# Routed layers of a five-part transformer kernel: the turn of the rows moved to the head of each step, and two attention loops written out

## The chip, the cores and the metric

The kernel runs on one core of a Trainium2 chip. The metric is the device time of one execution in microseconds (us), the median of several runs. The engines are named as in the profile: PE is TensorE (PEld its weight loads), DVE VectorE, ACT ScalarE, POOL GpSimd, SP the engine that only issues DMAs. Each engine works through its own list of instructions in order, and the engines wait for one another with semaphores.

## What is computed

2048 rows of 128 numbers, `x`, go through six layers, each added to `x`:

```python
x = x + 0.5 * L0_ffn(layernorm(x))    # F0: 8 experts, the best 2 of each row, and a shared one; all computed
x = x + L0_attn(layernorm(x))         # A0: causal attention, 16 heads, 8 sequences of 256 rows
x = x + 0.5 * L0_ffn(layernorm(x))    # F0 again
x = x + 0.5 * L1_ffn(layernorm(x))    # F1: 8 experts, each row goes to one of them
x = x + L1_attn(layernorm(x))         # A1: attention in windows of 64 rows
x = x + 0.5 * L1_ffn(layernorm(x))    # F1 again

# L1_ffn, for the expert i of a row
h = x @ w1[i] + b1[i]                 # 128 -> 1024
a, g = split(h)                       # 512 and 512
y = (a * sigmoid(g)) @ w2[i] + b2[i]  # 512 -> 128
```

## The kernel before, in words

The order of the work of every engine is written out by hand. `x` stays on the chip, in the tile `residual`. The six phases are F0, A0, F0, F1, A1, F1.

**A routed layer (F1).** Each row is written to a list of its expert in DRAM (`xs_dram`). The lists are cut into tiles of 128 rows, NS = 23 "slots" for the worst case, each with its expert's number in `eid`. `slot_tiles` walks t = -3 to 23 and calls in each step t the tasks of the engine in the order of a list, each with its distance `ahead` from t. Two buffers (`par`) serve each stage. For a slot i the stages are:

- SP `load` (ahead 3): fetches 128 rows from `xs_dram` into `xg`. It waits until slot i-2's rows are turned (`trx`) and its row numbers are read (`idu`).
- PE `turn_rows` (ahead 2, L1817): one transpose of the rows into PSUM bank `par`, after the load has landed.
- ACT `high` (ahead 2, L876) and DVE `low` (ahead 2, L1352 and L1354): split the turned rows into a high and a low part, `xgh` and `xgl`; the second instruction of `low` makes the row numbers `idu`.
- PE `up` (ahead 1, L1828 to L1830): six products of 512 columns, after `xl`.
- ACT `gate` (ahead 1, L882): the sigmoid. DVE `hidden` (ahead 1, L1361): the product with it.
- PE `turn_hidden` (ahead 0, L1838): four transposes. ACT `turned` (ahead 0, L889): their copy.
- PE `down` (ahead -1, L1847): four fp32 products, eight records in the trace. DVE `result` (ahead -1, L1369). POOL `put` (L674, in the last layer L669): an indirect DMA of the result.

In a step t before the change PE does up(t+1), turn_hidden(t), turn_rows(t+2), down(t-1); ACT does gate(t+1), turned(t), high(t+2); DVE does hidden(t+1), low(t+2), result(t-1). `up`, `down` and `result` first read the expert's number from `eid` into a register. In the first routed layer DVE also prepares attention weights at t = 4 and 8 (L915, L917, L922) and ACT at t = 6 (L710).

**An attention layer (A0, A1).** `sequences` calls `step` for t = -3 to 8 (eight sequences, NB = 8) on PE, ACT, DVE and POOL. The steps 1 to 4 are a hardware loop: `Fori` with two passes over a body of two steps, with waits and some addresses made from the loop's register. The other steps are written out. The backward branch has the line L386 in the trace. L1723 (the value product) is issued once in a step of PE, for sequence t+1.

Of the kernel before, what the change touches and what calls it, by code (L numbers as in the profile page):

```python
# [22 lines left out]
NB = 8  # L23
# [35 lines left out]
class Chain:  # L59
# [5 lines left out]
    def step(self, ins):  # L65
        self.n += 1
        ins.then_inc(self.sem, 1)
# [9 lines left out]
def macaron(nc, d, out, phases=("F0", "A0", "F0", "F1", "A1", "F1")):  # L77
    ctx = ExitStack()
    with ctx:
# [283 lines left out]
        def slot_tiles(tasks, other={}):  # L363

            for t in range(-3, NS + 1):
                for task, ahead in tasks:
                    if 0 <= t + ahead < NS:
                        task(t + ahead, (t + ahead) % 2, (t + ahead) // 2, t + ahead < 2)  # L370
                if t in other:
                    other[t]()

        def sequences(eng, step, then=None):

            def at(t):
                return lambda ahead: (t + ahead, (t + ahead) % 2) if 0 <= t + ahead < NB else None

            lo, pairs = 1, (NB - 4) // 2
            for t in range(-3, lo):
                step(at(t))
                if t == -3 and then:
                    then()
            with eng.Fori(0, pairs) as r:  # L386
                for u in range(2):
                    step(lambda ahead, u=u: (r * 2 + (lo + u + ahead), (lo + u + ahead) % 2))
            for t in range(lo + 2 * pairs, NB + 1):
                step(at(t))  # L390

        block = ctx.enter_context(nc.Block())

# [92 lines left out]
        def _(pool):  # L486
# [55 lines left out]
            for n, kind in enumerate(phases):  # L542
# [82 lines left out]
                elif kind[0] == "A":  # L625
# [4 lines left out]
                    def step(item):  # L630
# [8 lines left out]
                        for r in range(NR):  # L639
                            if r == NR // 2 and far:  # L640
                                rstd_of(s, far[0], slice(0, 2))
                            if now:
# [6 lines left out]
                                if is_last(now) and n in feeds:  # L649
                                    if 3 <= r < 6:  # L650
                                        rstd_of(ph[feeds[n]], 4 * nth[feeds[n]] + r - 3, slice((r - 3) * CH, (r - 2) * CH))
                                    if r == NR - 1:
                                        scatter(feeds[n], 0)

                    sequences(pool, step)
                else:
                    if m:
# [26 lines left out]
        def _(act):  # L684
# [22 lines left out]
            def attention_weights(n):  # L707

                act.wait_ge(setup["wsc"], 2 * attn.index(n) + 2)
                act.activation(wqkh[:], wqkf, ACT.Copy).then_inc(setup["wh"], 1)  # L710
                if attn.index(n) == 0:
                    act.wait_ge(ld["addw"], 16)
                    act.activation(addw[:], addf, ACT.Copy).then_inc(setup["ah"], 1)
# [15 lines left out]
            for n, kind in enumerate(phases):  # L729
# [57 lines left out]
                elif kind[0] == "A":  # L787
# [35 lines left out]
                    def step(item):  # L823
# [39 lines left out]
                        if nxt:  # L863
                            exponentials(*nxt, 0)
                            exponentials(*nxt, 1)

                    sequences(act, step)
                else:
                    turned_rows_kept(n, 3)
# [21 lines left out]
                    other = {}  # L891
                    if n in ready_in and n + 1 < len(phases):
                        other = {6: lambda: attention_weights(ready_in[n])}
                    slot_tiles([(gate, 1), (turned, 0), (high, 2)], other)


        @block.vector
        def _(dve):
# [10 lines left out]
            def attention_weights_scaled(n):  # L909

                a = int(phases[n][1])
                dve.wait_ge(ld["const"], 16 * len(LOADS["const"]))
                dve.wait_ge(ld["wqk"], 16 * (attn.index(n) + 1))
                dve.wait_ge(ld["lqk"], 16 * (attn.index(n) + 1))
                dve.tensor_tensor(wqkf, wqkf, lastf[a], ALU.subtract).then_inc(setup["wsc"], 1)  # L915
                dve.wait_ge(setup["wsc"], 2 * attn.index(n) + 1)
                dve.tensor_scalar(wqkf[:, 0, :], wqkf[:, 0, :], HD ** -0.5, None, ALU.mult).then_inc(setup["wsc"], 1)  # L917

            def attention_weights_low(n):

                dve.wait_ge(setup["wh"], attn.index(n) + 1)
                dve.tensor_tensor(wqkl[:], wqkf, wqkh[:].bitcast(F32), ALU.subtract).then_inc(setup["wl"], 1)  # L922
# [77 lines left out]
            for n, kind in enumerate(phases):  # L1000
# [150 lines left out]
                elif kind[0] == "A":  # L1151
# [151 lines left out]
                    def rest_of_layer():  # L1303
# [3 lines left out]
                        for c in range(1, 4):  # L1307
                            add_back(before, c)

                    sequences(dve, step, rest_of_layer if phases[n - 1] == "F1" else None)  # L1310
                else:
                    dve.wait_ge(ld["f1"], 16 * len(LOADS["f1"]))
# [61 lines left out]
                    other = {}  # L1374
                    if n in ready_in and n + 1 < len(phases):
                        other = {4: lambda: attention_weights_scaled(ready_in[n]),
                                 8: lambda: attention_weights_low(ready_in[n])}
                    slot_tiles([(hidden, 1), (low, 2), (result, -1)], other)
                    if n != LAST:
                        dve.wait_ge(s["back0"], 16 * (m + 1))  # L1380
                        add_back(s, 0)
# [3 lines left out]
        def _(pe):  # L1385
# [55 lines left out]
            for n, kind in enumerate(phases):  # L1441
# [348 lines left out]
                else:  # L1790
# [57 lines left out]
                                            v2_[:, bass.ds(e * HID + q * P, P)], start=q == 0, stop=q == 3)  # L1848
                        ins.then_inc(s["dn"], 1)

                    slot_tiles([(up, 1), (turn_hidden, 0), (turn_rows, 2), (down, -1)])

# [105 lines left out]
```

## Time and profile before

| | |
|---|---|
| median of 3 runs | 899.9 us (899.48 to 900.55) |
| the profiled execution | 892.43 us |
| its span, first to last instruction | 890.6 us |
| PE, busy | 751.6 us, 84% of the span |
| DVE, busy | 523.7 us, 59% |
| POOL, busy | 398.5 us, 45% |
| ACT, busy | 395.5 us, 44% |
| chain that ended last | PE 64%, DVE 16%, issue 8%, ACT 7% |

All times in the rows are from the start of the span. The first F1 layer has its slot steps from about 464 to 551 us, A1 lies between about 556 and 770 us, the last F1 layer has its slot steps from about 796 to 882 us; A0 is between about 117 and 323 us. "busy" of PE is modelled: matmuls are pipelined, and a record of a product of 512 columns is longer than the distance to the next. "idle before" in brackets is the time for which the engine sat idle before an instruction and, after the arrow, what ended it; "issue" is a wait for nothing that the profile shows.

### The profile page before, as it was taken

The numbers are of one execution on the slowest core, as the hardware profiler recorded it, in microseconds if no ns is written. First come the engines' busy times: TensorE is split into PE (matmuls) and PEld (weight loads), VectorE is DVE, ScalarE is ACT, GpSimd is POOL, SyncE is SP. The second block draws the span as 40 slices with busy tenths as digits, with TensorE's granted clock in tenths as the row PEclk, the third lists the DMA queues.
The fourth block names the chain that finished last, engine by engine and source line by source line (L and its number), as shares of the span: only waits on it lengthen the run. The fifth ranks groups of instructions, "written<-read, shape, count | busy, mean of one in ns | idle before, by whom it ended". The sixth has DMA issues, their size and how long they took to land.

```text
span 890.6 us, 21924 instructions
## 1 busy us (share of the span) xinstructions
PE 751.6 (84%) x8080; PEld 582.3 (65%) x8080; DVE 523.7 (59%) x1506; ACT 395.5 (44%) x740; POOL 398.5 (45%) x369
## 2 busy tenths in 40 slices
PE   3999968999999969899738895699979999538984
PEld 3887855666666648788626774477757777427774
DVE  6788866777776437888723432666646556423341
ACT  4445424777777634444213432265545554013331
POOL 3542142666666737246531322144434455422444
PEclk9999986999999858999958998799979996559998
DMA  8211930000000011100011111000000000112221
GB/s 285 83 49 49 374 102 1 3 1 3 0 0 2 1 73 48 48 24 13 28 66 28 40 40 57 16 2 3 3 4 2 3 3 2 71 33 30 35 35 11
DMA packets 20225, 37.21 MB, mean 42 GB/s; under 512 B 5033, under 2 KB 15026, under 8 KB 19618
## 3 DMA queue, kind: packets, MB, share of 16 engines
q1 hardware_dynamic: 14464, 29.44, 9.9%
q0 software_dynamic: 5072, 4.68, 2.6%
q10 hardware_dynamic: 594, 1.78, 0.5%
q8 instruction: 65, 1.06, 0.5%
q14 instruction: 30, 0.25, 0.1%
HBM read 30.16 MB, written 14.63 MB: 50 GB/s over the span
## 4 chain that ended last, share of the span: by engine, by line
PE 64%; DVE 16%; issue 8%; ACT 7%; DMA 2%; POOL 1%; POOLq 0%; DVEq 0%; SPq 0%; ACTq 0%
PE PS L1588 6%; PE PS L1488 5%; PE PS L1390 5%; PE PS L1391 4%; PE PS L1392 4%; PE PS L1595 4%; PE PS L1828 4%; DVE big L1361 3%; PE PS L1679 3%; PE PS L1675 3%; PE PS L1617 3%; ACT big L882 3%; PE PS L1830 3%; PE PS L1829 3%; PE PS L1623 2%
## 5 line engine op out<-in xcount | busy, mean ns | idle before, releaser
L647 POOL TENSOR_TENSOR big<-stage,big 128x512 f16<-128x512 f32 x160 | 183.8, 1165 | 132.1 <-ACT stage L821 132.0
L817 ACT ACTIVATE big<-PS 128x512 f16<-128x512 f32 x160 | 96.2, 601 | 38.2 <-PE PS L1652 23.8
L1217 DVE TENSOR_REDUCE mpad<-PS 128x4 f16<-128x512 f32 x96 | 66.7, 697 | 69.5 <-PE PS L1623 56.9
L821 ACT ACTIVATE stage<-PS 128x512 f32<-128x512 f32 x160 | 96.6, 604 | 2.9 <-POOL big L647 2.9
L1588 PE MATMUL PS<-masksb,identb 128*128 128x512 bf16 x256 | 90.5, 400 | 4.6 <-ACT stage L821 1.6
L1488 PE MATMUL PS<-w,big 128*128 128x128 f32 x576 | 80.2, 283 | 11.8 <-DVE big L1113 11.5
L1488 PEld LDWEIGHTS PS<-w,big 128*128 128x128 f32 x576 | 72.4, 193 | 21.6 <-DVE big L1113 16.4
L803 ACT ACTIVATE stage<-PS 128x512 f16<-128x512 f32 x64 | 38.8, 607 | 106.4 <-PE PS L1392 57.2
L1075 DVE SCALAR_TENSOR_TENSOR residual<-PS,cw,residual 128x128 f32<-128x128 f32 x288 | 80.5, 342 | 4.5 <-PE PS L1488 4.5
L764 ACT ACTIVATE big<-PS,b 128x512 f32<-128x512 f32 x72 | 49.3, 684 | 68.3 <-PE PS L1392 68.2
L1361 DVE TENSOR_TENSOR big<-PS,big 128x512 f32<-128x512 f32 x46 | 31.8, 691 | 81.0 <-ACT big L882 81.0
L493 POOL TENSOR_TENSOR rstd<-ve,halfpow 128x4 f32<-128x4 f32 (+1 forms) x32 | 28.1, 878 | 109.0 <-DVE ve L1187 63.5
L882 ACT ACTIVATE big<-PS 128x512 f32<-128x512 f32 x46 | 27.5, 597 | 102.1 <-PE PS L1830 102.1
L1113 DVE SCALAR_TENSOR_TENSOR big<-PS,b,big 128x512 f32<-128x512 f32 x72 | 53.8, 747 | 31.3 <-ACT big L764 30.6
L669 POOL DMA_INDIRECT out_x<-att,idu x23 | 35.9, 1561 | 57.1 <-DVE att L1369 56.1
L1217 DVE TENSOR_REDUCE mtmp<-PS 128x4 f32<-128x512 f32 x64 | 43.6, 691 | 28.5 <-PE PS L1617 28.4
L1828 PE MATMUL PS<-v1h,xgh 128*128 x92 | 42.9, 466 | 20.4 <-DVE xgl L1352 20.4
L1595 PE MATMUL PS<-masksb,identb 128*128 128x224 bf16 x304 | 54.0, 276 | 0.0
L674 POOL DMA_INDIRECT yt_dram<-att,idu x23 | 22.5, 979 | 70.2 <-DVE att L1369 70.2
L1390 PE MATMUL PS<-xTh,wqkh 128*128 128x256 f32 x128 | 45.8, 358 | 8.6 <-issue 4.7
L1847 PE MATMUL PS<-v,big 128*128 x368 | 49.0, 276 | 1.9 <-DVE att L1369 1.4
L1847 PEld LDWEIGHTS PS<-v,big 128*128 128x128 f32 x368 | 44.7, 192 | 2.8 <-issue 2.8
(251 smaller groups left out, 1797.4 us busy)
## 6 DMA issues: line engine op xcount, KB each, us to landing
xs_dram<-in_c_zero SPq DMA_DIRECT2D x8, 1032.0 KB, 20.7
stage<-in_w SPq DMA_DIRECT2D x8, 512.0 KB, 3.5
last_row<-in_w_last SPq DMA_DIRECT2D x8, 512.0 KB, 3.5
q<-xs_dram SPq DMA_DIRECT2D x46, 64.5 KB
v<-in_w SPq DMA_DIRECT2D x1, 2048.0 KB, 8.2
big<-in_wqk SPq DMA_DIRECT2D x2, 512.0 KB, 5.3
out_x<-residual SPq DMA_DIRECT2D x1, 1024.0 KB, 4.0
stage<-in_w ACTq DMA_DIRECT2D x1, 896.0 KB, 9.1
```

Source lines behind the costliest of these rows:

```text
L647: pool.tensor_tensor(prob16[1][:, at_r, :, :], prob[:, r % 2, :, :], prob16[0][:, at_r, :, :], ALU.subtract).then_inc(s["pl"], 1)
L817: act.activation(prob16[0][:, (NR * par + r) % 8, :, :], sc, ACT.Exp)
L821: act.activation(prob[:, r % 2, :, :], sc, ACT.Exp).then_inc(s["pf"], 1)
L1075: dve.scalar_tensor_tensor(out=X[:, tile, :], in0=PS[:, 6 + k % 2, t * P:(t + 1) * P], scalar=cw[:, tile, EXPERT[q]:EXPERT[q] + 1], in1=X[ ...
L1217: dve.tensor_reduce(dst, PS[:, r % 2, :].rearrange("p (g k) -> p g k", g=G), AX.X, ALU.max, negate=True).then_inc(s["mx"], 1)
L1361: dve.tensor_tensor(hid[:, par, :], PS[:, 2 + par, :], act_s[:, par, :], ALU.mult).then_inc(s["h"], 1)
L1390: pe.matmul(out_, wh, xh, start=True, stop=False)
L1488: ins = pe.matmul(PS[:, 6 + k % 2, t * P:(t + 1) * P], hid[:, k % 2, t * P:(t + 1) * P], w2[:, EXPERT[q], :], start=True, stop=True)
L1588: pe.matmul(PS[:, bank, :].rearrange("p (g k) -> p g k", g=G), identb[:], masksb[:, which, :].unsqueeze(1).broadcast_to([P, G, P]), start= ...
L1595: pe.matmul(PS[:, 7, 2 * H * (HD + 1):], identb[:], masksb[:].rearrange("p a c -> p (a c)")[:, 0:512 - 2 * H * (HD + 1)], start=True, stop ...
L1828: pe.matmul(o, xgh[:, par, :], vh[:, bass.ds(at, HID)], start=True, stop=False)
L1847: ins = pe.matmul(PS[:, 7, 0:P], hT[:, par, q * P:(q + 1) * P], v2_[:, bass.ds(e * HID + q * P, P)], start=q == 0, stop=q == 3)
```

## The change

In the two routed layers `turn_rows` on PE, `high` on ACT and `low` on DVE stand first in each step, ahead of `up`, `gate` and `hidden`. Distances, waits and buffers are the same. In both attention layers the loop is gone: all twelve steps are written out, on the four engines that have the loop; where a wait's value is then zero or negative it falls away.

```diff
-            lo, pairs = 1, (NB - 4) // 2
-            for t in range(-3, lo):
+            for t in range(-3, NB + 1):
                 step(at(t))
                 if t == -3 and then:
                     then()
-            with eng.Fori(0, pairs) as r:
-                for u in range(2):
-                    step(lambda ahead, u=u: (r * 2 + (lo + u + ahead), (lo + u + ahead) % 2))
-            for t in range(lo + 2 * pairs, NB + 1):
-                step(at(t))
...
-                    slot_tiles([(gate, 1), (turned, 0), (high, 2)], other)
+                    slot_tiles([(high, 2), (gate, 1), (turned, 0)], other)
...
-                    slot_tiles([(hidden, 1), (low, 2), (result, -1)], other)
+                    slot_tiles([(low, 2), (hidden, 1), (result, -1)], other)
...
-                    slot_tiles([(up, 1), (turn_hidden, 0), (turn_rows, 2), (down, -1)])
+                    slot_tiles([(turn_rows, 2), (up, 1), (turn_hidden, 0), (down, -1)])
```

## Rows read from the trace of the kernel before

**Rows 1.** The page, 40 slices: the granted TensorE clock in tenths.
```profile
PEclk9999986999999858999958998799979996559998
```
**Rows 2.** Busy time by stretch, steady slot steps of the two routed layers (columns in each row).
```profile
477.60:542.50 64.90, 58.62 (x361) 49.33 (x361) 28.63 (x80) 24.79 (x58) 18.68 (x19) 1.00 0.13 39
809.10:874.00 64.90, 58.63 (x361) 49.31 (x361) 25.96 (x76) 23.86 (x57) 29.67 (x19) 1.00 0.24 34
```
**Rows 3.** The chain that ended last, one slot step: start, length, what.
```profile
503.25 0.61 ACT big L882
...
503.88 0.69 DVE big L1361
504.57 0.27 DVE xgl L1352
504.84 0.14 issue
```
**Rows 4.** Timeline of PE's weight loads, the same step: start, length, engine, line.
```profile
504.98 0.19 PEld L1828 LDWEIGHTS PS<-v1h,xgh 128*128 128x128 f32 x1 [0.52 <-issue]
...
506.23 0.59 PEld L1838 LDWEIGHTS PS<-ident,big 128*128 128x128 f32 x4
506.79 0.14 PEld L1817 LDWEIGHTS PS<-ident,q 128*128 128x128 f32 x1
506.89 0.97 PEld L1847 LDWEIGHTS PS<-v,big 128*128 128x128 f32 x8
508.38 0.19 PEld L1828 LDWEIGHTS PS<-v1h,xgh 128*128 128x128 f32 x1 [0.52 <-issue]
```
**Rows 5.** Timeline of DVE, the row numbers and the result of this step.
```profile
504.75 0.21 DVE L1354 SCALAR_TENSOR_TENSOR idu<-q,valid,restm 128x1 uint32<-128x1 f32 x1
505.51 0.29 DVE L1369 SCALAR_TENSOR_TENSOR att<-PS,b_all 128x128 f32<-128x128 f32 x1 [0.56 <-issue]
```
**Rows 6.** Timeline of PE in the first F0, the first products of two units.
```profile
78.01 0.48 PE L1390 MATMUL PS<-v1h,w1h 128*128 128x512 f32 x1
...
80.75 0.48 PE L1390 MATMUL PS<-v1h,w1h 128*128 128x512 f32 x1
```
**Rows 7.** Timeline of PE, the first slot steps of the first routed layer.
```profile
463.18 0.45 PE L1817 MATMUL PS<-ident,q 128*128 128x128 f32 x1 [6.91 <-DMA q<-xs_dram]
...
464.52 0.29 PEld L1828 LDWEIGHTS PS<-v1h,xgh 128*128 128x128 f32 x1 [1.18 <-issue]
...
466.82 0.22 PEld L1817 LDWEIGHTS PS<-ident,q 128*128 128x128 f32 x1
...
477.63 0.19 PEld L1828 LDWEIGHTS PS<-v1h,xgh 128*128 128x128 f32 x1 [0.52 <-issue]
```
**Rows 8.** Timeline of SP: the issues of the first two loads of rows.
```profile
461.28 1.92 SPq L457 DMA_DIRECT2D q<-xs_dram  x2
```
**Rows 9.** Timeline of POOL: the last result put away.
```profile
882.39 1.56 POOL L669 DMA_INDIRECT out_x<-att,idu  x1 [0.30 <-issue]
```
**Rows 10.** Timeline of DVE at t = 4: attention weights between slot steps.
```profile
488.49 1.21 DVE L915 TENSOR_TENSOR big<-big,stage 128x1024 f32<-128x1024 f32 x1
```
**Rows 11.** PE's four branches (ns, min/median/max), and what PE did after the longest.
```profile
L386 PEldq COMPARE_BRANCH  x4: 83/161/4832, 215.5 to 698.6; - x4
...
652.01 0.57 PE L1390 MATMUL PS<-xTh,wqkh 128*128 128x256 f32 x1 [4.66 <-issue]
```
**Rows 12.** Busy time by stretch: three steps of A1, from one L1723 to the next.
```profile
629.15:657.19 28.04, 23.38 (x403) 17.40 (x403) 13.73 (x28) 11.69 (x23) 10.77 (x11) 0.88 0.02 3
657.19:680.75 23.56, 22.84 (x404) 17.09 (x403) 13.52 (x28) 12.64 (x26) 10.33 (x10) 0.93 0.01 3
680.75:702.67 21.92, 21.20 (x403) 15.80 (x403) 13.54 (x28) 11.89 (x25) 10.57 (x11) 1.00 0.01 2
```
**Rows 13.** DMA queues in two stretches: all packets of 216:260, q8's of 647:653.
```profile
DMA packets 1, 0.01 MB, mean 0 GB/s; under 512 B 0, under 2 KB 0, under 8 KB 0
...
q8 instruction: 3, 0.05, 5.4%
```
Columns of the stretches in rows 2 and 12: start and end, length in us; busy us (and instructions) of PE, PEld, DVE, ACT and POOL; granted TensorE clock; busy share of the DMA engines; GB/s.

## The prediction

> **What bounds the kernel now.** I read the page first: PE is the busiest engine with 84% of the span, but an average over six phases says little. So I went to the chain of work that ended last, and from it to the two places that the diff touches.
>
> The routed layers come first. In the steady slot steps the period is 3.40 us (first product's load at 504.98, the next at 508.38 [rows 4]); over 19 steps it is 64.9 / 19 = 3.42, the same in both layers, and the clock is at its upper level, 2.4 GHz, throughout [rows 2]. PE isn't the bound there: before every slot's products its weight loads sit idle for 0.52 us [rows 4]. The chain shows why [rows 3]: the products of slot t+1 end, then gate (0.61), hidden (0.69), low (0.27) and 0.14 until PE starts again; with 1.67 for the products themselves and two gaps of 0.02 that is 3.42. But gate and hidden of slot t+1 have nothing to do with low, which serves slot t+2. Low is in this chain only because it stands behind hidden in DVE's list (and high behind gate and turned in ACT's). It is a circle made by order, not by data.
>
> Then the loop. Of PE's four backward branches three are short and one takes 4.83 us, and PE idles for 4.66 us after it [rows 11]. In A1 the step with it lasts 28.04 us and the next 23.56, where an undisturbed one lasts 21.92; the granted clock, 1.00 in the undisturbed step, is 0.88 and 0.93 in these two [rows 12]: the clock fell to 1.2 GHz after the pause and came back in the second.
>
> **Part 1: the new order in the routed layers.** No instruction is added or removed; three move forward on their engines.
>
> PE: turn_rows(t+2) now comes ahead of up(t+1). Up(t+1) needs low(t+1), and that was made from the turn at the head of the step before. Time from a turn to its xl: the turn's load to the end of its product 0.4, high 0.3, low 0.3, the start on PE 0.14, so some 1.15 us after the head of a step, against a whole step available. The wait is gone with 1.6 us to spare. What is late next? PE itself. By the rows of its loads [rows 4]: six products 506.23 - 504.98 = 1.25, four transposes 0.56, the turn 0.10, eight loads of down 0.97 of which the last overlaps the next by 0.08, so 0.89. Sum 2.80 us. A second source is F0, where PE runs the same products, four transposes and eight down records without a pause: 80.75 - 78.01 = 2.74 [rows 6], and with the turn 2.84. I take 2.82.
>
> Is another circle longer than 2.82? From the first product's load, gate starts at 1.68, hidden ends at 3.00; turn_hidden of that slot is due at 2.82 + 1.25 = 4.07: 1.0 to spare. Turned ends about 2.8, down needs it at 4.6. Result waits for down and for the read of the expert's number, which now starts only after hidden is issued; in the present order it starts 0.95 before result, behind low [rows 5]. So result starts near 2.31 + 0.97 = 3.3 and ends at 3.6; down of the next slot wants it at 4.6. Low of slot t+3, queued behind result, then starts near 3.6 instead of 3.5, with 2 us of room before its products. POOL needs 1.56 + 0.30 = 1.86 us for a put [rows 9], less than 2.82. SP: a load of slot i+2 starts 0.2 us after idu of slot i, and a load takes 1.9 us from issue to the turn (461.28 to 463.18 [rows 7, 8]). Both moved forward with the turn: 1.35 + 1.9 = 3.3 us after the head of a step, due two steps later, at 5.6. Room 2.3 us.
>
> So each steady interval goes from 3.42 to 2.82: 0.60 us, times 19 intervals in each layer, 2 x 11.4 = 22.7 us.
>
> The first steps run at 1.2 GHz: the six products' loads take 2.30 us (464.52 to 466.82) instead of 1.25 [rows 4, 7]. From the first products to those of slot 3 it is 13.1 us now (464.52 to 477.63 [rows 7]). After: up(0) stands behind turn_rows(1). The second load is issued at about 462.85 (the two issues end at 463.20 [rows 8]), lands 1.9 later, so up(0) starts some 0.4 later than now. Then slot 0's products and a turn, 2.8 at half clock; slot 1's with four transposes, 3.6; slot 2's with down as well, partly after the clock is back, 3.5. Sum 10.3 against 13.1: 2.7 gained, in each layer. Bounds: 1.5 if the clock comes back one step later, 3.5 if one earlier.
>
> Against it: at t = 4 of the first routed layer DVE spends 1.21 us and a second, shorter instruction on attention weights between two slot steps [rows 10]. Now DVE's slack hides it (the period stays 3.42). With 2.82 low would be ready about 5.8 after its step's head against 5.6: 0.2 to 0.3 lost, once. The tail after the last products (down, result, put) has no turns in it and stays.
>
> Part 1: 22.7 + 5.4 - 0.3 = 27.8 us. Ends: steady period 2.80 gives 28.6, 2.90 gives 24.8.
>
> **Part 2: the loops written out.** A0 and A1 each get two more steps of code and lose two branches per engine. On DVE, ACT and POOL no branch lies on the chain for more than a tenth of a us. In A0 it is hidden on PE: the median of the four is 0.16 us [rows 11], and during the second pass, 216 to 260 us, one single packet of instructions was fetched by all engines together, so PE found the body where it was [rows 13]. In A1 the branch at 647 us is followed by three fetches of PE's instructions in 6 us [rows 13]: the body was no longer there. Written out, there is no jump, and nothing to refetch. Gain: (28.04 - 21.92) + (23.56 - 21.92) = 7.8 us, of which 4.7 is the pause and 3.1 the low clock and the restart [rows 11, 12]. Ends: 4.7 if the clock falls there for another reason anyway, 8.5 with the loop's register work gone. A0: 0, ends -0.5 and +0.5. Does straight code have a cost of its own? The stretch 680.75 to 702.67 runs out of the loop into the steps written out behind it, whose blocks are fetched for the first time, and it takes the same 21.92 with PE busy for all but 0.7 us [rows 12]. I take 0.
>
> What the skill says of this: the Trainium skill, "Runtime: NRT & Kernel Launch", section "Instruction fetch mechanics", holds that fetching runs ahead in sequence, that crossing a block is mostly hidden, and that a taken branch to a target outside the present window of two pages stalls. In A1 the trace agrees (4.83 us). Read strictly it would have A0's branch stall too; that is rival (f). A0's single packet speaks against it.
>
> **The sum.** 27.8 + 7.8 = 35.6 us. Made against the profiled execution: its span goes from 890.6 to 855.0, its time from 892.4 to 856.8. The median of the runs lies 7.5 us above the profiled time before; I carry the same offset: 899.9 - 35.6 = 864.3 us.
>
> **The rivals.**
> (a) The routed steps find another bound near 3.05 us: PE's sequencer reads two registers in each step and issues 38 PE instructions (2 x 361 / 19 [rows 2]), and now nothing lets it catch up while PE waits. For it: the period is so regular that any small wait appears in every step. Against it: the register reads are done while down's loads are still running. Time: 0.23 x 38 = 8.7 more, 873.
> (b) The written-out A1 gives little: the clock falls there all the same, or PE waits for blocks of straight code now and then (14 or so more blocks). Time: 864.3 + 3 to 8, about 869.
> (c) The moved instructions let the chip's clock behave better: a denser start brings 2.4 GHz back earlier in each F1, and the low stretch at A1's end (the digits 6, 5 and 5 of slices 34 to 36 [rows 1]) is shorter. Time: 855 to 859.
> (d) Slower: turn_rows at the head of a step makes a late load of rows stop the products of the slot before, which now only wait for their own. Place: PE before L1817. Price: half of what a load takes beyond 4.3 us (two periods less the 1.35 to its issue), in each of some 41 steps. It decides from a period of 3.42 + 7.8 / 41 = 3.61 on, that is loads of 5.9 us or more; at 6.5 us the period is 3.93 and the kernel at 899.9 - 7.8 + 41 x 0.51 = 913. Against it: 1.9 us in the one load that PE waited for; for it: only that indirect writes share the DMA engines, whose busy share is 0.24 in the last layer [rows 2].
> (e) The order changes nothing (the idle 0.52 is PE's own restart after down, not low's wait): then only part 2 stays, 892. The chain names low, and low ends 0.14 before each restart, so this has little.
> (f) A0's second pass pays for its branch as well, and writing it out gives there what it gives in A1: another 7.8, for 856.5. Against it: one packet in 44 us [rows 13], where A1 fetches three in 6 us after its branch.
>
> **How the numbers follow.** Forecast 0.65, (a) 0.10, (b) 0.09, (c) 0.08, (d) 0.03, (e) 0.03, (f) 0.02. Two runs of this kernel can be told apart from about 0.2%, 1.8 us. Faster by more than that: all but (d) and a part of (e), 0.96; same 0.01; slower 0.03. The range runs from 858 (steady period 2.80, good clock, and a part of c) to 873 (a and b inside).
>
> **What would show it.** In the changed trace: steady L1828 to L1828 of 2.82 and no idle before it; PEld's "issue" idle of 0.52 gone; L1352 early, during the products; the chain in these stretches PE alone; no branch of L386; A1's steps all at 21.9 with the clock at 1.00; A0's unchanged at 22.3. Wrong if L1817 waits for a DMA in the steady steps, if L1828 shows "issue" with low long done, or if A1 has a pause elsewhere.

## The result, and the profile after

| | before | after |
|---|---|---|
| median of the runs | 899.7 us (896.7 to 900.6) | 858.7 us (855.9 to 865.9) |
| ratio | | 0.956, 95% interval 0.950 to 0.963 |
| the profiled execution / its span | 892.4 / 890.6 us | 858.5 / 856.7 us |
| median in the later comparison, side by side on another chip | 893.5 us | 858.9 us |
| ratio there | | 0.962, 95% interval 0.957 to 0.967 |

The forecast was 864.3 us, between 858 and 873. From profile to profile the kernel lost 33.9 us where I had 35.6, and on the second chip 34.6 from median to median. On the first chip the runs of before lay 7 us above their own profile and those of after didn't; that offset, which I had carried over, is the difference between 864 and 859. The ratios leave out executions that lie more than 1.5% above the fastest of their kernel; the medians and ranges hold all of them.

In the steady slot steps the profile shows what the steps called for. Busy time by stretch, the changed kernel, from the products of slot 3 to those of slot 22 in both layers (columns as in [rows 2]):

```profile
476.43:531.02 54.59, 54.33 (x362) 47.90 (x361) 28.46 (x80) 26.68 (x58) 18.61 (x19) 1.00 0.15 44
786.33:840.04 53.71, 53.71 (x361) 47.80 (x361) 25.98 (x76) 25.68 (x57) 28.75 (x19) 1.00 0.28 40
```

19 intervals in 64.9 us have become 19 in 54.6 and 53.7, that is 2.87 and 2.83 each, and in the second layer PE is busy for the whole of it. The chain that ended last, one slot step of the changed kernel, against [rows 3]:

```profile
501.30 0.44 PE PS L1832 x4
501.73 0.89 PE PS L1841 x8
502.62 0.11 PE PS L1811
502.73 0.24 PE PS L1822
```

ACT and DVE have left the chain; the turn (L1811) costs its 0.11 and the products (L1822) start behind it with no idle time. DVE in the same step, its timeline:

```profile
501.96 0.69 DVE L1355 TENSOR_TENSOR big<-PS,big 128x512 f32<-128x512 f32 x1 [1.29 <-ACT big L876]
502.79 0.29 DVE L1363 SCALAR_TENSOR_TENSOR att<-PS,b_all 128x128 f32<-128x128 f32 x1
503.08 0.29 DVE L1346 TENSOR_TENSOR xgl<-PS,xgh 128x128 fp32r<-128x128 f32 x1
```

Low (L1346) runs 0.6 us after the head of the step at 502.46, for products that come a whole step later, at 505.3.

In A1 all steps in the middle are alike. Busy time by stretch, from one value product to the next (L1723 in [rows 12]), two steps in the middle of the changed kernel:

```profile
617.11:638.95 21.84, 21.20 (x403) 15.79 (x403) 13.47 (x28) 11.84 (x25) 10.57 (x11) 1.00 0.01 2
638.95:660.79 21.84, 21.20 (x403) 15.79 (x403) 13.47 (x28) 11.84 (x25) 10.57 (x11) 1.00 0.01 3
```

The steps of 28.04 and 23.56 us are gone, and an undisturbed step is 0.08 us shorter than in the loop.

The page's row of the clock, against [rows 1]:

```profile
PEclk9999986999999955999995999699999998557998
```

The 5s at A0's end (slices 15 and 16, where before has a 5 and an 8) and those at A1's end are still there; the low stretch at A0's end is even a little longer. This row is where the rest of the story lies.

### The profile page after: what moved, and what is told of

The parts are those of the page before. It is cut to its first block, busy times and chain, and to the rows that moved or that the text cites. A ratio compares the mean times of both kernels' runs of the same rounds, so it can differ in the third digit from the quotient of the medians.

```text
span 856.7 us, 21302 instructions
## 1 busy us (share of the span) xinstructions
PE 741.1 (87%) x8080; PEld 577.9 (67%) x8080; DVE 523.0 (61%) x1506; ACT 398.5 (47%) x740; POOL 398.6 (47%) x369
## 3 DMA queue, kind: packets, MB, share of 16 engines
q1 hardware_dynamic: 14464, 29.44, 10.3%
## 4 chain that ended last, share of the span: by engine, by line
PE 71%; DVE 12%; issue 7%; ACT 3%; DMA 3%; POOL 1%; SPq 1%; POOLq 0%; DVEq 0%; ACTq 0%
PE PS L1582 7%; PE PS L1482 6%; PE PS L1384 5%; PE PS L1841 4%; PE PS L1589 4%; PE PS L1385 4%; PE PS L1386 4%; PE PS L1673 4%; PE PS L1669 3%; PE PS L1611 3%; PE PS L1822 3%; PE PS L1824 3%; PE PS L1823 2%; PE PS L1617 2%; PE PS L1832 2%
## 5 line engine op out<-in xcount | busy, mean ns | idle before, releaser
L1482 PEld LDWEIGHTS PS<-w,big 128*128 128x128 f32 x576 | 72.6, 194 | 19.7 <-DVE big L1107 16.2
L1107 DVE SCALAR_TENSOR_TENSOR big<-PS,b,big 128x512 f32<-128x512 f32 x72 | 53.8, 748 | 30.9 <-ACT big L758 30.6
L1355 DVE TENSOR_TENSOR big<-PS,big 128x512 f32<-128x512 f32 x46 | 31.8, 692 | 60.8 <-ACT big L876 60.8
L500 POOL TENSOR_TENSOR v1l<-stage,v1h 128x1024 fp32r<-128x1024 f32 x8 | 19.0, 2372 | 52.7 <-ACT v1h L712 52.7
## 6 DMA issues: line engine op xcount, KB each, us to landing
q<-xs_dram SPq DMA_DIRECT2D x46, 64.5 KB, 1.8
```

The costliest lines, as they stand in the source:

```text
L1107: dve.scalar_tensor_tensor(out=hid[:, k % 2, :], in0=PS[:, 3 + 2 * (k % 2), :], scalar=b1[:, EXPERT[q], 1:2], in1=act_s[:, k % 2, :], op0= ...
L1482: ins = pe.matmul(PS[:, 6 + k % 2, t * P:(t + 1) * P], hid[:, k % 2, t * P:(t + 1) * P], w2[:, EXPERT[q], :], start=True, stop=True)
```

## The experiments

**The order alone, and the written-out loops alone.** The first has three lists changed and keeps the loops; the second is its complement.

```diff
-                    slot_tiles([(gate, 1), (turned, 0), (high, 2)], other)
+                    slot_tiles([(high, 2), (gate, 1), (turned, 0)], other)
...
-                    slot_tiles([(hidden, 1), (low, 2), (result, -1)], other)
+                    slot_tiles([(low, 2), (hidden, 1), (result, -1)], other)
...
-                    slot_tiles([(up, 1), (turn_hidden, 0), (turn_rows, 2), (down, -1)])
+                    slot_tiles([(turn_rows, 2), (up, 1), (turn_hidden, 0), (down, -1)])
```

> The kernel before with the new order in the routed layers alone; the attention loops stay. My theory: the order accounts for 27.8 us of the forecast (two layers of 19 steady intervals 0.6 us shorter, 2.7 us in the first steps of each, less 0.3), so some 872 us beside 899.7, steady intervals of 2.83 us, and the backward branch of A1 still takes 4.8 us on PE, with steps near 28 and 23.5 us. Rival: most of the 41 us came from the written-out steps, because the loops cost more in the timed runs than in the one profiled; then this kernel is at 880 or above.

> The changed kernel with the old order in the routed layers; only the loops are written out. My theory: 7.8 us less than the kernel before, all from A1, so about 892, with steady slot intervals of 3.42 us. Rival (the loops cost more in timed runs than in the profile): 13 us less or more, 887 or below.

Measured beside 893.8 us for the kernel before (19 executions): the order alone took 856.1, 861.4, 871.2 and 876.4 us, too wide for a close comparison (it was timed again, below), with steady intervals of 2.83; the loops written out alone 894.0 us, ratio 0.998 with the interval 0.995 to 1.002. In the slot steps the order does what was forecast. The writing out doesn't: 7.8 us were expected and none can be seen.

Its profile shows where they went. The execution profiled was one of the slowest, 899.6 us, so only stretches are compared here, not the whole. The kernel with the loops alone written out, two stretches: a step in the middle of A1, and A1's end up to the first products of the last layer:

```profile
658.58:680.42 21.84, 21.20 (x403) 15.79 (x403) 13.46 (x28) 11.84 (x25) 10.57 (x11) 1.00 0.01 3
723.39:803.20 79.81, 56.50 (x720) 41.21 (x719) 32.73 (x136) 18.63 (x37) 35.32 (x34) 0.54 0.09 29
```

The same two in the kernel before are the steps of [rows 12] and this stretch:

```profile
723.80:796.30 72.50, 48.65 (x719) 36.71 (x718) 33.75 (x136) 18.42 (x37) 35.45 (x34) 0.63 0.09 32
```

A1's steps are the 7.9 us shorter that they should be. But behind them the same 719 or 720 matmuls and their surroundings take 79.81 us instead of 72.50, with a mean clock of 0.54 instead of 0.63. Cut finer, in the kernel with the loops written out alone:

```profile
723.39:729.70 6.31, 6.31 (x118) 4.56 (x118) 3.44 (x5) 4.84 (x11) 4.39 (x4) 0.99 0.01 3
729.70:768.00 38.30, 38.30 (x489) 27.16 (x489) 16.73 (x63) 11.93 (x23) 14.37 (x13) 0.50 0.01 2
```

and in the kernel before:

```profile
723.80:742.50 18.70, 18.21 (x380) 12.73 (x379) 10.60 (x18) 9.62 (x20) 8.80 (x8) 1.00 0.01 3
742.50:768.00 25.50, 23.42 (x298) 18.68 (x298) 14.42 (x71) 6.99 (x14) 11.11 (x11) 0.50 0.01 1
```

In both, TensorE goes down to 1.2 GHz near A1's end. In the one it does so 6.3 us after the last value product, in the other 18.7 us after it, in the middle of work that keeps PE busy for all of the time. The 12.4 us of work between are done at half speed. Of the 12.4 us that this adds, 7.3 are left at the first products of the last layer; PE has idle time before them (it is busy for 7.0 of the last 28.3 us in the kernel before), and that takes up the rest. 7.9 us gained, 7.3 lost. The 7.2 us by which this whole execution is longer than the profiled one of before are something else: they arise before the routed layers, whose first products start at 472.1 us instead of 464.5, after one more low stretch, from 163.0 to 176.7 us.

It isn't so in every execution. The ten timed executions of the kernel with the loops written out alone lie in three groups, by their mean granted clock: three at 887.1 to 887.5 us (0.898), five at 893.5 to 894.9 (0.887 to 0.888), two at 899.6 (0.882). The first group has 6 us less than the median of the kernel before, and it is the smaller part.

**Only A1 written out**, A0 keeps its loop:

```diff
+            lo, pairs = 1, (NB - 4) // 2 if looped else 0
...
+            if pairs:
+                with eng.Fori(0, pairs) as r:
...
-                    sequences(pe, step)
+                    sequences(pe, step, looped=kind == "A0")
```

> The kernel before with the loop of A1 alone written out; A0 keeps its loop, and the routed layers the old order. My theory: A0's loop costs nothing, so this is as fast as the kernel with both written out, about 892, and PE's first backward branch in A0 takes 0.2 us. Rival: A0's loop too pays in the timed runs; then this kernel is slower than the one with both written out by 3 to 8 us.

Measured: 894.7 us, ratio 0.996 (0.992 to 1.000), beside 894.0 with both written out. A0's loop costs nothing that can be seen: its two branches on PE take 242 and 76 ns in this kernel, and rival (f) of the prediction is out. This profile, of a median execution, too has the early fall of the clock:

```profile
718.30:798.37 80.07, 56.50 (x720) 41.21 (x719) 32.76 (x136) 18.64 (x37) 35.35 (x34) 0.54 0.09 29
```

**The kernel before, once more.**

> The kernel before, unchanged, profiled a second time. The first profiled execution (892.4 us) was 7.3 us below the median of the timed ones (899.7). If that is spread between executions, in the granted clock, this profile lies anywhere between 892 and 901 and its stretches at 1.2 GHz differ in length. If a branch is slow in some executions only, A0's branch at about 215 us takes several us here and A0's step with it is longer than 22.3.

The execution took 894.9 us, with steps of 27.85 and 23.63 in A1 and the branch at 4.67 us. The same stretch at A1's end has the mean clock 0.64 (0.63 in the first profile), so the early fall isn't in it. A0's branch is short again, 0.24 us. The difference to the first profile, 2.5 us of span, arises by the routed layers:

```profile
117.00:463.00 346.00, 307.52 (x3313) 229.44 (x3311) 234.49 (x668) 179.78 (x326) 192.95 (x181) 0.88 0.06 21
```

against 304.44 us of PE and a clock of 0.90 in the same stretch of the first profile. So the difference between these two executions is the clock's, as one theory of the expectation had it. Set against this profile, the one with A1 alone written out shows the exchange whole: A1 takes 145.5 us instead of 153.5 from its first to its last value product, the stretch behind it 80.1 instead of 72.4, and the spans are 892.9 and 893.1 us.

**Which of the three lists matters.** Three variants of the changed kernel, each with a part of the old order: PE's new order alone, ACT's and DVE's alone, and all but DVE's.

> The changed kernel with the old order on ACT and DVE (high behind gate and turned, low behind hidden); only PE turns the rows first. My theory: the circle products, gate, hidden, low stands in DVE's list and stays, so the steady interval between the products of two slots is 3.42 us as before, with PE idle 0.4 to 0.5 us in each. Rival (the turn on PE is what mattered): 2.83 us.

> The changed kernel with the old order on PE (turn_rows behind turn_hidden); ACT and DVE have high and low first. My theory, from the rows of the kernel before: the turn's product ends 2.18 us after the first product's load, then high 0.28, low 0.29, three starts of 0.04 and 0.14 on PE: an interval of 2.97 us, so most of the gain without touching PE. Rival: high now makes gate wait for the turn, hidden comes late and the interval is 3.4 us or more.

> The changed kernel with the old order on DVE alone (low behind hidden). My theory: DVE's list alone holds the circle of 3.42 us, so the interval stays at 3.42. Rival (ACT's queue was the cause): 2.83.

Measured intervals between the products of two slots: 3.42, 2.99 and 3.36 us (forecast 3.42, 2.97 and 3.42). PE's weight loads in the first, with PE's new order and the old one elsewhere:

```profile
522.41 0.14 PEld L1811 LDWEIGHTS PS<-ident,q 128*128 128x128 f32 x1
523.12 0.19 PEld L1822 LDWEIGHTS PS<-v1h,xgh 128*128 128x128 f32 x1 [0.56 <-issue]
```

The turn is early and the products wait as they did, because low comes when it came. In the second, with ACT and DVE changed alone, there is no such wait:

```profile
522.86 0.14 PEld L1811 LDWEIGHTS PS<-ident,q 128*128 128x128 f32 x1
522.97 0.97 PEld L1841 LDWEIGHTS PS<-v,big 128*128 128x128 f32 x8
524.03 0.19 PEld L1822 LDWEIGHTS PS<-v1h,xgh 128*128 128x128 f32 x1
```

The turn ends, high and low follow at once, and down's eight loads cover all but 0.1 us of them. So DVE's and ACT's lists hold 0.43 of the 0.59 us, and PE's move brings the last 0.16 on top, and nothing by itself. With DVE's list old and the others new the interval is 3.36: the chain still runs from the products over gate and hidden to low, so PE's and ACT's moves without DVE's bring 0.06. These three were one execution each; most of their intervals agree within 0.03 us, their whole times (902.9, 879.1 and 890.8 us) carry the clock's spread.

The last of the three shows what that spread can do. A1 is written out in it as in the changed kernel, and yet one of its middle steps takes 31.15 us instead of 21.84, because the clock is low for 23.6 us of it while PE is busy all the time:

```profile
606.40:637.55 31.15, 31.15 (x403) 22.37 (x403) 13.09 (x27) 11.56 (x23) 10.52 (x11) 0.62 0.01 2
613.10:636.70 23.60, 23.60 (x275) 16.95 (x274) 9.11 (x19) 6.90 (x13) 8.25 (x9) 0.50 0.01 2
```

**Why one branch takes 4.7 us and three don't.** A0's loop body on PE is shorter than A1's. Making it as long, with filling products that nobody reads:

```diff
-FILL = {"A0": 2, "A1": 3}
+FILL = {"A0": 10, "A1": 3}
```

> The kernel before with its loops, and 10 instead of 2 filling products per round in A0 (their result is used by nobody), so that A0's loop body on PE is as long as A1's (some 80 products and 80 weight loads more in each step). My theory: the backward branch takes 4.8 us in A1 because its body no longer fits where PE's instructions are kept, so A0's first backward branch now takes 4 to 5 us as well, with fetches of instructions behind it. Rival: what makes A1's branch slow is something else in A1, and A0's stays at 0.2 us.

The kernel takes 945.2 us, since each A0 step is now 29.86 us long. What counts is this, PE's rows, first a step of A0, then one of A1, then the four branches:

```profile
212.64:242.50 29.86, 29.56 (x409) 23.20 (x409) 16.44 (x33) 16.20 (x33) 15.07 (x15) 1.00 0.01 2
688.51:710.41 21.90, 21.25 (x403) 15.78 (x403) 13.54 (x28) 11.88 (x25) 10.50 (x11) 1.00 0.01 3
```

```profile
L386 PEldq COMPARE_BRANCH  x4: 76/147/223, 238.3 to 750.2; - x4
```

A0's body has 409 products and 409 loads in a step, more than A1's 403, and its backward branch takes 0.22 us. And A1's branch, whose code wasn't touched, takes 0.22 us too, and its step is 21.90 instead of 28. My theory of the length is wrong. What A1's branch costs hangs on something that 160 more instructions per step in A0 change: perhaps where A1's body lies in the code. That is a guess; no run moved the body by itself, and this is one execution. In the four profiles whose A1 code stands where it stood (two of before, two with the order alone) the branch takes 4.39 to 4.83 us each time. The Trainium skill, "Runtime: NRT & Kernel Launch", section "Instruction fetch mechanics", has a taken branch stall where its target is outside a window of two pages; the slow branch agrees with that. But the same section says that "there's no instruction cache that benefits from spatial locality", and here two bodies of more than 800 products and loads per step, two steps each, were run a second time with a branch of 0.22 us; where the two disagree, the measurement decides.

**The whole change against the order alone**, side by side and with more executions, and two attempts at a better kernel:

> The changed kernel, timed side by side with the kernel that has the new order alone. My theory by now: writing the loops out takes a pause of 4.8 us out of A1, but in most executions the TensorE clock then falls to 1.2 GHz some 12 us earlier at A1's end and stays low 20 us longer, which costs 7 us; so this kernel's executions fall in two groups, near 857 and near 865, and its median lies within 4 us of the kernel with the order alone. Rival (writing out brings its 7.9 us in full): the median is 6 to 9 us below that kernel.

> The new order alone, the loops kept. My theory: about 864 in the median, 26 to 30 us below the kernel before, steady intervals of 2.83 us. Rival (writing out is worth its 7.9 us): 866 or more, that is 7 us or more above the changed kernel.

| | median us | lowest to highest | ratio to before (893.5) |
|---|---|---|---|
| the change | 858.9 | 852.6 to 865.2 | 0.962 (0.957 to 0.967) |
| the order alone | 862.8 | 858.2 to 870.0 | 0.967 (0.962 to 0.971) |

The change is 3.9 us ahead of the order alone, about half of what the loops cost in the profile, between the two forecasts (within 4, and 6 to 9); the two intervals overlap, so that it is ahead at all isn't shown. The two groups of executions that I expected near 857 and 865 are not there either: the six lie at 852.6, 857.2, 857.4, 860.4, 864.5 and 865.2. At the same mean granted clock the change does come out ahead: 852.6 us against 858.2 at 0.910, 860.4 against 863.8 at 0.899, single executions each. What these executions look like at A1's end, from the last value product to the first products of the last layer, in the profiles of the two:

```profile
707.90:776.39 68.49, 42.42 (x721) 31.83 (x720) 35.01 (x137) 17.99 (x38) 35.45 (x34) 0.73 0.10 34
```

for the change, and within 0.1 us the same length for the order alone (707.86 to 776.38). This time neither has the early fall. Over all profiles of the study, the stretch is 79.8 to 80.4 us in four of eight kernels or executions with A1 written out and otherwise unchanged there, and 68.5 to 73.5 in the other four; with the loop it was 68.5 to 72.6 in all five. Five aren't enough to call the loop safe. Nor is it the pause, with its 10 us of low clock in mid-A1, that keeps the clock up at the end: the kernel with A0's longer loop has no pause in A1 and no early fall (72.6 us), and neither have the two profiles of the change. The four early falls have something else in common: all are in kernels that keep an old list somewhere in the routed layers. The three profiles with A1 written out and the whole new order (two of the change, one of the next experiment) took 68.5 to 73.5 us. So what the writing out is worth may depend on what runs before it; why was not found.

**Two losses at the slots' start, mended.**

```diff
-                        other = {6: lambda: attention_weights(ready_in[n])}
+                        other = {-3: lambda: attention_weights(ready_in[n])}
...
-                        other = {4: lambda: attention_weights_scaled(ready_in[n]),
-                                 8: lambda: attention_weights_low(ready_in[n])}
+                        other = {-3: lambda: attention_weights(ready_in[n])}
...
+                    e_first = pe.value_load(eid[0:1, 0:1], min_val=0, max_val=E - 1)
...
-                        e = pe.value_load(eid[0:1, i:i + 1], min_val=0, max_val=E - 1)
+                        e = pe.value_load(eid[0:1, i:i + 1], min_val=0, max_val=E - 1) if i else e_first
```

> The changed kernel with two losses of its first slot steps mended: the attention weights of the first routed layer are prepared at t = -3, where DVE and ACT wait for the rows, and PE reads the first slot's expert number before the slots begin, not behind the wait for the second load. My theory: the longer intervals of the first routed layer (3.29 and 3.15 beside 2.83) are gone, 0.9 us, and the products of slot 0 start 0.5 to 0.8 us earlier in each layer; together 1.9 to 2.5 us less, 0.25% of the time. Rival: the preparation delays the first split of rows, and nothing is gained.

In the profile the later start of slot 0 goes, and the longer intervals are fewer. PE's first turns and products of the first routed layer, the changed kernel:

```profile
465.72 0.45 PE L1811 MATMUL PS<-ident,q 128*128 128x128 f32 x1 [6.95 <-DMA q<-xs_dram]
467.27 0.48 PE L1811 MATMUL PS<-ident,q 128*128 128x128 f32 x1 [1.10 <-DMA q<-xs_dram]
468.28 0.79 PE L1822 MATMUL PS<-v1h,xgh 128*128 x1 [0.53 <-issue]
```

and this one:

```profile
465.05 0.47 PE L1810 MATMUL PS<-ident,q 128*128 128x128 f32 x1 [1.16 <-DMA q<-xs_dram]
465.18 0.77 PE L1823 MATMUL PS<-v1h,xgh 128*128 x1
```

From the second turn to the products it is 0.13 us instead of 1.01. In the last layer, where PE's early read is the only edit, it is 0.27 instead of 0.77. From slot 3 to slot 22 the first layer takes 53.8 us instead of 54.6, but that isn't owed to the moved weights: the order alone has them in their old place and takes 53.7 (below). From the first turn to the products of slot 22 the two layers together are 2.3 us shorter than in the first profile of the change and 1.3 shorter than in its later one. The time: 859.4 us (853.3 to 870.9), ratio 0.959 (0.953 to 0.965), beside 858.9 for the change. One or two us gained in the profile can't be told apart in the runs.

**More filling products at the attention layers' ends.**

```diff
-                        for _ in range(FILL[kind]):
+                        for _ in range(FILL[kind] + (TAIL_FILL[kind] if i >= NB - 2 else 0)):
```

> The changed kernel with more filling products (their result is used by nobody) in the last two steps with scores of each attention layer: 5 instead of 2 per round in A0, 7 instead of 3 in A1. They cost PE some 0.09 us each at full clock, 5 to 8 us in all if nothing hides them. Theory: the clock falls at A0's and A1's end (41 and 61 us at 1.2 GHz in the changed kernel's profile) because PE's work thins out there; denser work keeps 2.4 GHz longer and gives back 5 us or more. Rival: the clock falls all the same, and the kernel is 3 to 8 us slower.

864.7 us (862.1 to 877.4), ratio 0.968 (0.964 to 0.972): the median is 5.8 us above the change's, as the rival had it, though the intervals overlap. The profile is of the slowest execution, 877.4 us. In it the clock is low for 20.5 and 17.1 us at A0's end instead of one stretch of 41, but for 23.9 us in the middle of A1, where a step takes 31.14 us; the kernel with DVE's old list had just such a step without any more filling, so it can't be laid to the filling. The other executions point to the theory's first half: four of the six have a mean granted clock of 0.909 to 0.911, where the change has 0.893 to 0.910. But they take 862.1 to 864.7 us, and the change's execution at 0.910 took 852.6. So the filling seems to keep the clock up more often, and to cost PE some 10 us for it. What makes the clock fall stays open.

## Why the prediction was right, point by point

**The circle.** Right, and by the mechanism named: low queued behind hidden, high behind gate and turned. Beyond the prediction: the three moves aren't equal. DVE's and ACT's together are worth 0.43 us per step, PE's alone is worth nothing, and I hadn't priced them one by one. Moving DVE's is what the rest needs: without it the other two bring 0.06.

**The steady interval.** 2.82 forecast, 2.83 measured. PE's rows added up to it, the transfer from F0 was 0.01 too long. Rival (a), PE's sequencer, showed in two single intervals of the first layer (below) and never as the steady bound: in the second layer PE is busy for 53.71 of 53.71 us. (e) fell, (d) too: the turn waits for a load only in the first two slots.

**The clock at the layers' start, rival (c).** Its first half came true. In every profile with the new order on all three engines the low stretch at the start of the first routed layer lasts 23.9 us, in both profiles of the kernel before 27.3; in the last layer the clock comes back 5.0 us after the first products instead of 7.6. Its second half did not in the profile compared here: the low stretch at A1's end is 61.4 us in both. The median, 858.7, lies in this rival's range of 855 to 859, but for the most part by the offset, not by its mechanism.

**The first steps.** The mechanism was right, but the sizes were off. (In the prediction 13.1 less 10.3 is given as 2.7; it is 2.8.) The products of slot 0 come 2.56 us after the first turn in the first layer (465.72 to 468.28) and 1.76 in the second, where I had 1.34 + 0.4 = 1.7. The term that failed is the cost of standing behind the second load: I counted the load's landing, but not that PE reads the expert's number only after that wait, 1.01 us from the second turn to the products in the first layer, 0.77 in the second. That the second layer's 1.76 meets the forecast is luck: its second load lands 1.0 us after the first and not 1.55, and the read takes what that saves. Then the clock came back 3.4 us after the first products instead of 8.3, so slots 0 to 3 took 8.15 us instead of 9.9. Together, from the first turn to the products of slot 3: 14.45 us [rows 7] against 10.71, 3.7 gained where I had 2.7; in the second layer 3.3.

**Attention weights in the first layer.** Forecast 0.3 lost, once; in this profile the layer's 19 intervals took 0.9 more than the second layer's (54.59 against 53.71). The interval from 487.85 to 491.14 is 3.29, 0.46 too long, where the rows called for it, but by another value than I named. DVE's timeline of the changed kernel there, and the weight load that closes the interval:

```profile
485.82 1.21 DVE L909 TENSOR_TENSOR big<-big,stage 128x1024 f32<-128x1024 f32 x1
487.07 0.43 DVE L911 TENSOR_SCALAR big<-big 128x512 f32<-128x512 f32 x1
487.74 0.68 DVE L1355 TENSOR_TENSOR big<-PS,big 128x512 f32<-128x512 f32 x1
488.54 0.28 DVE L1346 TENSOR_TENSOR xgl<-PS,xgh 128x128 fp32r<-128x128 f32 x1
```

```profile
491.14 0.19 PEld L1822 LDWEIGHTS PS<-v1h,xgh 128*128 128x128 f32 x1 [0.43 <-issue]
```

Low (L1346) ends at 488.82, 2.3 before its products, in time. Hidden (L1355) is the late one: it ends 0.57 after the step's products began, in a steady step 0.16 after (502.65 against 502.49). PE's sequencer passes its wait that much later, and it still has the turn's wait and the read of the expert's number to do before the next products, which then start with 0.43 of "issue" idle. That is argued from these rows, and it doesn't happen each time. In the later execution of the same kernel hidden is late by 0.58 as well, and the interval is 3.00; the layer took 53.9. In the order alone, with the weights in the same place, hidden is late by 0.29 and the interval is 2.83:

```profile
485.45 0.68 DVE L1361 TENSOR_TENSOR big<-PS,big 128x512 f32<-128x512 f32 x1
474.52:528.22 53.70, 53.70 (x362) 47.79 (x361) 28.64 (x80) 26.68 (x58) 18.70 (x19) 1.00 0.15 45
```

The whole layer (the second of these lines) is as fast as the second one there, 53.70. So the weights can be prepared between the slots at no cost at all, and the last experiment but one, which moves them away and takes 53.8, doesn't show that they cost the 0.9. A second long interval, 3.15 us up to 508.46, has the same "issue" idle (0.29) and no cause in the rows.

**The routed layers in sum.** From the first turn to the products of slot 22: 79.4 to 65.3 us and 79.0 to 64.5 us, 28.6 gained; forecast 27.8. From median to median on the second chip the order alone brought 30.7.

**The branch.** In the profile it gives what was forecast: A1 from its first to its last value product 153.6 to 145.1 us, 8.5 gained, 7.8 forecast, A0 nothing. In the timed runs it gives nothing alone, and with the new order 3.9 us that aren't clear of the spread. The step that failed is "a pause removed comes out of the time": where the loops alone were written out, the clock took 7.3 of the 7.9 us back behind it, and with the new order about half is missing in the medians. In the two profiles of that comparison A1 is 6.8 us shorter (151.9 to 145.1), but the routed layers begin 6.7 us later, behind one more low stretch in A0, from 162.5 to 176.2 us. Such a stretch is in three of the eight profiles with A0 written out and in none of the six with its loop; that is too few to blame the writing out of A0. I had this as rival (b), "the clock falls there all the same", and priced it at 3 to 8 us, but at 0.09, and placed it where the branch was, not 80 us later. The reason for the branch's cost, a body no longer there when it is too long (my theory for the experiment), is wrong as well.

**What balances it.** That the whole came within 1 us of the forecast on the second chip (34.6 against 35.6) is in part luck: the order brought 2.9 more than its 27.8 and the writing out 3.9 less than its 7.8. On the first chip the median of 858.7 lies 5.6 below the forecast, because I carried an offset of 7.5 us between one profiled and three timed executions that was only their spread; six executions of the change spread over 12.6 us, so the 0.2% that I gave for telling two runs apart was far too fine. The span of the profiles: 2.5 us lost before the routed layers (A0's two low stretches are 10.2 and 41.0 us instead of 6.8 and 34.1; the unchanged kernel, profiled again, has the same 10.2 and 41.0), 28.6 and 8.5 gained, 0.7 lost between and at the end: 33.9.

## What to carry to other kernels

When a stage for slot t+2 stands in an in-order queue behind one for t+1, it joins their chain although no data ties them; look in the chain of waits for neighbours that have no data in common, and move the early stage ahead on every engine that holds it, since moving it on one alone may bring nothing. Before moving a step ahead of a wait, ask also what reads and register loads now stand behind that wait. And a pause of the busiest engine is worth its length only while the clock behind it stays the same: time such an edit alone, with enough executions to see their spread, and look which of them was profiled before its trace is taken for the reason.

## What the runs showed of the hardware that I had not expected

- The granted clock fell to 1.2 GHz and stayed there while PE was busy all the time: 38.3 us of 38.3 at 0.50 in the kernel with the loops written out alone.
- The same work at A1's end and the wait behind it took 68.5 to 80.4 us over the kernels of the study, by when the clock fell; in the two profiles of the change 73.5 and 68.5. A step in the middle of A1 took 21.84 or 31.15 us.
- A backward branch on PE took 0.22 or 4.4 to 4.8 us with the same body; the short one came with a longer A0 in front of it, in one execution.
- A read of a number into a register, placed behind a DMA's wait, put 1.01 us between the start of that wait's transpose and the next products, against 0.13 us when read before; in the last layer 0.77 against 0.27.
